# A sandwich of attention and feed-forward: where the low weight slice, the first norm chain and the first loads stand

## What was changed

The loops of `prepare` are written out, and groups 8 and 9, which the rolled loops made beyond the end, are left out. The first loads of attention come after the stores of the sixth group (j = 5), not after those of the fourth. The low part of the weight slice goes from GpSimd at step 2 to VectorE at step 18 of each head. In the last head the steps of the norm chain are set anew, and the test of the low weights ("cut") goes from step 33 to 28, ahead of the first moments on VectorE.

```diff
-                for e in range(BATCH):
-                    with sp.Fori(e * QG // 2, (e + 1) * QG // 2) as i:
-                        for u in range(2):
...
-                    if e == 0:
+                for j in range(GROUPS):
+                    u = j % 2
+                    tok = slice(j * GT, (j + 1) * GT)
+                    sp.wait_ge(lo_ready, 3 * (j + 2))
...
+                    if j == QG + 1:
 
                         for u in range(2):
                             sp.wait_ge(stored[u], STORES * 16 * (QG // 2 + 1))
-                        sp.wait_ge(lo_ready, 3 * (QG + 1))
                         load_qk(sp, A, q_dram, k_dram, 0, 0)
                         load_v(sp, A, v_dram, 0, 0)
...
-                        rstd_of(j + 2, u)
+                        if j + 2 < GROUPS:
+                            rstd_of(j + 2, u)
...
-                        xnT_out(j + 1, 1 - u)
+                        if j + 1 < GROUPS:
+                            xnT_out(j + 1, 1 - u)
...
-                        moments(j + 2, u)
+                        if j + 2 < GROUPS:
+                            moments(j + 2, u)
...
-                            if c == 0:
+                            if c == 0 and j + 2 < GROUPS:
                                 dve.wait_ge(t_ready, j + 1)
                                 normalise(j + 2, u)
...
-                        turn(j + 1, 1 - u)
+                        if j + 1 < GROUPS:
+                            turn(j + 1, 1 - u)
...
 NEXT = {name: STEP for STEP, names in {
-    27: ("y_turn", "y_out"), 29: ("project", "attention_moments", "attention_rstd", "attention_normalise"),
-    30: ("add_attention",), 32: ("x1_moments", "x1_rstd", "x1_normalise"), 33: ("cut",), 36: ("n_turn", "n_out", "n_low"), 38: ("y_turn_1", "y_out_1"),
+    27: ("y_turn", "y_out"), 28: ("project", "cut", "attention_moments"), 31: ("attention_rstd", "attention_normalise"),
+    33: ("add_attention", "x1_moments"), 35: ("x1_rstd", "x1_normalise"), 37: ("n_turn", "n_out", "n_low"),
+    39: ("y_turn_1", "y_out_1"),
 }.items() for name in names}
...
-                        if p == 2:
-
-                            pool.wait_ge(w_hi_ready, h + 1)
-                            part = ds(h * (FFN_COLS // HEADS), FFN_COLS // HEADS)
-                            pool.tensor_tensor(W["w_lo"][:, part], w_raw[:, :],
-                                               W["w_hi"][:, part].bitcast(F32), ALU.subtract)\
-                                .then_inc(w_lo_ready, 1)
...
+                        if p == STEPS // 2 - 2:
+
+                            dve.wait_ge(w_hi_ready, h + 1)
+                            part = ds(h * (FFN_COLS // HEADS), FFN_COLS // HEADS)
+                            dve.tensor_tensor(W["w_lo"][:, part], w_raw[:, :], W["w_hi"][:, part].bitcast(F32),
+                                              ALU.subtract).then_inc(w_lo_ready, 1)
```

More of the change, by code:

```diff
@@ L372, in _ @@
                     sp.dma_start(W[n][:, :], s).then_inc(ffn_loaded, 16)
-                for e in range(BATCH):
-                    with sp.Fori(e * QG // 2, (e + 1) * QG // 2) as i:
-                        for u in range(2):
[L376 to L385, removed]
-                    if e == 0:
+                for j in range(GROUPS):
+                    u = j % 2
+                    tok = slice(j * GT, (j + 1) * GT)
+                    sp.wait_ge(lo_ready, 3 * (j + 2))
+                    for c in range(KV):
+                        sp.dma_start(q_dram[0, c * P:(c + 1) * P, tok], qh[u][:, c, :].bitcast(F32))\
+                          .then_inc(stored[u], 16)
+                    sp.dma_start(k_dram[0, :, tok], kh[u][:, :].bitcast(F32)).then_inc(stored[u], 16)
+                    sp.dma_start(k_dram[1, :, tok], kl[u][:, :].bitcast(F32)).then_inc(stored[u], 16)
+                    sp.wait_ge(v_ready, j + 1)
+                    sp.dma_start(v_dram[:, :, j * TPG:(j + 1) * TPG, :], vp[u][:, :, :, :]).then_inc(stored[u], 16)
+                    if j == QG + 1:
                         for u in range(2):
                             sp.wait_ge(stored[u], STORES * 16 * (QG // 2 + 1))
-                        sp.wait_ge(lo_ready, 3 * (QG + 1))
                         load_qk(sp, A, q_dram, k_dram, 0, 0)
@@ L428, in _ @@
                 rstd_of(1, 1)
-                with pool.Fori(0, GROUPS // 2) as i:
+                for i in range(GROUPS // 2):
                     for u in range(2):
                         j = 2 * i + u
-                        rstd_of(j + 2, u)
+                        if j + 2 < GROUPS:
+                            rstd_of(j + 2, u)
                         pool.wait_ge(vf_ready, 1 + j + 1)
@@ L454, in _ @@
                 xnT_out(0, 0)
-                with act.Fori(0, GROUPS // 2) as i:
+                for i in range(GROUPS // 2):
                     for u in range(2):
@@ L520, in _ @@
                 dve.wait_ge(x_loaded[1], 16)
-                with dve.Fori(0, GROUPS // 2) as i:
+                for i in range(GROUPS // 2):
                     for u in range(2):
                         j = 2 * i + u
-                        moments(j + 2, u)
+                        if j + 2 < GROUPS:
+                            moments(j + 2, u)
                         dve.wait_ge(hi_ready, 3 * j + 1)
@@ L558, in _ @@
                 turn(0, 0)
-                with pe.Fori(0, GROUPS // 2) as i:
+                for i in range(GROUPS // 2):
                     for u in range(2):
@@ L937, in body @@
                             weigh_sum(job, h)
+                        if last and p == NEXT["cut"]:
+                            dve.wait_ge(cut_noted, HEADS)
+                            dve.tensor_scalar(W["w_cut"][:, :], W["w_cut"][:, :], 0.0, None, ALU.not_equal)\
+                               .then_inc(cut_noted, 1)
+                            dve.wait_ge(cut_noted, HEADS + 1)
+                            dve.reduce_max(F.cut[:, :], W["w_cut"][:, :], AX.X).then_inc(F.cut_found, 1)
+                            dve.wait_ge(F.cut_counted, 1)
+                            dve.tensor_copy(F.cut_count[0:1, 0:1], s_max[2][0:1, 0:1]).then_inc(F.cut_known, 1)
                         if last and p == NEXT["attention_moments"]:
```

## What the kernel has to compute

```python
x = x + layernorm(attention(layernorm(x)))      # x: 2 x 2048 x 128, 8 heads of 128, 2 KV heads
x = x + layernorm(ffn(layernorm(x)))            # 128 -> 512 -> 512 -> 512 -> 128, ternary weights

# attention: keys and values come up from 32 latents per KV head
q = (x @ wq).reshape(B, T, 2, 4, 128)
k = einsum('bkhl,ld->bkhd', (x @ wk_down).reshape(B, T, 2, 32), wk_up)
v = einsum('bkhl,ld->bkhd', (x @ wv_down).reshape(B, T, 2, 32), wv_up)
probs = softmax(causal(einsum('bqhrd,bkhd->bhrqk', q, k) * 128 ** -0.5))
y = einsum('bhrqk,bkhd->bqhrd', probs, v).reshape(B, T, 1024) @ wo
# ffn
h = silu(x @ w1.T * s1) * (x @ w2.T * s2)
h = gelu(h @ h1.T * sh1); h = gelu(h @ h2.T * sh2); return h @ w3.T * s3
```

## The kernel as it stood

| | before |
|---|---|
| median of 3 runs | 893.94 us |
| profiled execution, its own time | 891.19 us |
| its span | 889.1 us |
| TensorE busy (matmul) | 835.7 us, 94% |
| VectorE busy | 642.3 us, 72% |
| ScalarE busy | 553.9 us, 62% |
| GpSimd busy | 654.1 us, 74% |
| mean granted TensorE clock | 0.971 of full speed |

### Its profile

One profiled execution on the slowest core, in us unless ns is written; L12 is line 12 of the kernel. 1 busy time (PEld: TensorE's weight loads), 2 busy tenths in 40 slices (PEclk: granted clock), 3 DMA queues, 4 the chain that ended last, 5 costly groups with the idle time before them and its releaser, 6 DMA issues. The chain is left out here.

```text
span 889.1 us, 13763 instructions
## 1 busy us (share of the span) xinstructions
PE 835.7 (94%) x4474; PEld 601.2 (68%) x4474; DVE 642.3 (72%) x1728; ACT 553.9 (62%) x1005; POOL 654.1 (74%) x504
## 2 busy tenths in 40 slices
PE   5857999999999999999999999999978999999995
PEld 4434767677677677676767767767656788787764
DVE  7957677777777777777777777777754778777765
ACT  2531666666666666666665666666545777777874
POOL 3630989899898898999989989889962344443332
PEclk9975999999999999999999999999998999999998
DMA  5578230420303303133042130331001010100000
GB/s 149 178 223 279 78 90 1 107 66 24 91 22 85 90 18 90 32 75 90 1 106 58 33 91 17 90 80 59 1 1 48 24 36 12 36 25 13 13 13 25
DMA packets 25204, 57.11 MB, mean 64 GB/s; under 512 B 4656, under 2 KB 13872, under 8 KB 21808
## 3 DMA queue, kind: packets, MB, share of 16 engines
q1 hardware_dynamic: 25136, 56.25, 23.4%
HBM read 37.32 MB, written 14.20 MB: 58 GB/s over the span
## 5 line engine op out<-in xcount | busy, mean ns | idle before, releaser
L743 POOL TENSOR_TENSOR rest<-prob 128x896 f16<-128x896 f32 (+2 forms) x315 | 504.8, 1633 | 60.7 <-ACT prob L844 60.7
L844 ACT ACTIVATE prob<-s_t 128x512 f32<-128x512 f32 (+1 forms) x576 | 303.3, 575 | 184.3 <-PE s_t L1001 99.8
L891 DVE TENSOR_REDUCE mpart<-s_max 128x1 f32<-128x512 f32 x384 | 261.2, 690 | 105.9 <-PE s_max L987 102.3
L987 PE MATMUL s_max<-ks,qs 96*128 96x512 f32 (+3 forms) x640 | 281.9, 449 | 5.0 <-DVEq L879 4.9
L1042 PE MATMUL acc<-prob,vs 128*99 128x512 bf16 (+3 forms) x640 | 225.1, 357 | 5.3 <-DVE rest L743 3.1
L1044 PE MATMUL acc<-rest,vs 128*99 128x512 f16 (+3 forms) x640 | 215.1, 347 | 0.0
L1001 PE MATMUL s_t<-qs,ks 128*128 128x512 f32 (+3 forms) x640 | 202.0, 389 | 0.0
L887 DVE CUSTOM_DVE_ANT_0 s_max<-s_max,mask_q 128x128 f32<-128x128 f32 (+3 forms) x256 | 125.9, 497 | 32.2 <-PE s_max L987 30.9
L987 PEld LDWEIGHTS s_max<-ks,qs 96*128 96x128 f32 x640 | 124.6, 196 | 29.3 <-issue 5.0
L1001 PEld LDWEIGHTS s_t<-qs,ks 128*128 128x128 f32 x640 | 121.6, 195 | 10.0 <-ACT prob L844 0.4
L1042 PEld LDWEIGHTS acc<-prob,vs 128*99 128x99 bf16 x640 | 80.3, 126 | 46.5 <-issue 12.1
(11 more groups left out here) (147 smaller groups left out, 960.5 us busy)
## 6 DMA issues: line engine op xcount, KB each, us to landing
ks<-k_parts SPq DMA_DIRECT2D x48, 256.0 KB, 6.3
qs<-q_parts SPq DMA_DIRECT2D x46, 256.0 KB, 4.1
vs<-v_parts SPq DMA_DIRECT2D x16, 396.0 KB, 5.0
q_parts<-qh SPq DMA_DIRECT2D x16, 256.0 KB, 2.2
q_parts<-ql SPq DMA_DIRECT2D x2, 2048.0 KB, 14.7
ql<-y_lat SPq DMA_DIRECT2D x8, 512.0 KB, 3.0
ffn_w_raw<-in_ffn_w SPq DMA_DIRECT2D x8, 352.0 KB, 3.0
out<-f_res SPq DMA_DIRECT2D x7, 256.0 KB, 2.3
```

The source lines that it names most:

```text
L743: eng.tensor_tensor(rest[n][:, 0:width], prob[n][:, 0:width], prob[n][:, :].bitcast(BF16)[:, 1::2][:, 0:width], ALU.subtract).then_inc(don ...
L844: act.activation(prob[k % NP_BUF][:, at:at + width], s_t[n % ST_BANKS][:, 0:width], ACT.Exp, scale=ESCALE).then_inc(exp_done, 1)
L891: dve.reduce_max(found, scores, AX.X).then_inc(max_done, 1)
L987: pe.matmul(bank[:, 0:width], qs[e][0:SROWS, q:q + P], ks[e][0:SROWS, c * GT:c * GT + width], start=True, stop=True).then_inc(smax_ready, 1)
```

## A guess before measuring

The prediction took two idle stretches of TensorE, in the first stage and the last head, to carry the change. Its sum was 893.9 - 9 - 5 + 0.5 = 880.4 us, given as 880.5 us, range 876 to 886.

## On the chip

Faster: a run takes 1.4% less time than it did.

The changed kernel takes 881.76 us (median of 4 runs, 880.07 to 884.39), against 894.10 us (893.29 to 895.35) for the kernel before: a ratio of 0.9863, 95% interval 0.9834 to 0.9893. Timed again beside other kernels it took 881.32 us against 892.09 us, a ratio of 0.9881 (0.9865 to 0.9896). Its profiled execution took 880.07 us with a span of 878.2 us, 10.9 us less than before (889.1).

A forecast was written before the change was run, and what follows sets the result against it.

The forecast's parts named there:

- The first stage, forecast at 9 us less: Before the first scores: loads behind the sixth group's stores end the copy's 10.10 us wait; scores start near 62.5, not 71.41.
- VectorE sets the pace behind the first scores, and the low clock stays: Just behind the first scores: VectorE paces the scores, and TensorE's low clock is expected there as before; no size given.
- The last head, forecast at 5 us less: End of the last head: spread norm chain and early test remove most of 8.5 us of waits and slower matmuls; some returns.
- The heads between, forecast at 0.5 us more: Middle heads: GpSimd's 1.7 us less buys nothing, VectorE's 1 us more per head fits its waits; 0.5 us lost over eight.
- The way to the other side, 898 us: Mid-head score-bank waits lose 1 us per head, late loads hold the first scores, gains fall to 4 us: about 898 us.

## Looking back

### Why the prediction was right

The forecast was 880.5 us with a range of 876 to 886; 881.76 us was measured, 12.3 us less than before. Its two gains, 9 and 5 us, were right in place and near in size; its one loss, 0.5 us, was too small and for the wrong reason. The main cause of the gain is the order of SyncE's loads and stores in the first stage: with everything of that stage changed and nothing else the kernel took 883.18 us (ratio 0.9884), and with the loads then put back ahead of the fifth group's stores 890.61 us, so the order carries 7.4 us. The written-out loops without the two groups beyond the end carry 3.3 us more.

**The first stage, forecast at 9 us less.** Right in mechanism. The loads no longer stand ahead of the fifth group's stores, the seventh group's copy no longer waits 10.1 us, and the stage ends by SyncE's row of issues. It brought 7.9 us in the trace: the copy ran at 49.67 us, not at the 48.6 forecast, and SyncE was done at 62.5, not 61.5. In all eight profiles the first scores came 1.0 us after the end of SyncE's last issue of the stage, early or late. The Trainium skill states in DMA: Bandwidth & Descriptors, section Queues, rings and completion order, that each DMA engine takes the descriptors of a ring in their order. The trace agrees: before, the last of the fifth group's stores landed 5.8 us after its issue, behind the loads, and 2.6 us after it in the changed kernel; these stores, issued from 48.11 us on, held the copy until 57.04, and with only the loads moved back they held it 9.46 us again. The other part of the delay is the issue itself, which came at 48.11 us before and at 45.03 us in the changed kernel.

**VectorE sets the pace behind the first scores, and the low clock stays.** Right for the first 14 us: from 72 to 78 us of the changed kernel VectorE was busy 5.86 of 6.00 us and TensorE's granted clock was 0.50 of full, its level of 1.2 GHz, after TensorE had stood idle from 57 to 63 us. TensorE shows as busy there too (5.87 us), but its weight loads waited 4.5 us in all for VectorE between 63.4 and 78 us. From 78 to 84 us VectorE was busy only 2.81 us and TensorE 5.97, still at 0.50: there TensorE itself, at the low clock, sets the pace. It was 0.50 between 72 and 90 us before too.

**The last head, forecast at 5 us less.** Right in size: 5.3 us in the trace. The test waits for nothing now, and the one long wait for a rest became shorter ones of 1.86, 1.28 and 0.34 us, with 1.20 us for the second norm. So more of the waits came back than the forecast had it: in sum they fell from 6.9 us (3.09, 2.91, and 0.9 for a copy of the sums) to 4.7, only 2.2 us. The clock makes up the rest in this profile. In the 37 us before the last stage of the kernel before it was granted at 0.91, in the same part of the changed kernel at 1.00, which is 0.09 x 37 = 3.3 us as an estimate, where the forecast had counted 2.5. This split is not fixed, though. In the second profile of the changed kernel, and in the one with the slice back on GpSimd, the clock fell after the stop of 1.86 us and was 0.95 over these 37 us, while the wait of 1.28 us was gone; the stretch from step 20 to the last stage took 39.19 and 39.63 us, against 39.13 with the clock full. So TensorE at the low clock used up a wait that it would else have had, and the gain of some 5 us is that of waits and clock together. With the chain and the test alone changed, the stretch took 39.60 us in place of 44.39 and the kernel 886.59 us.

**The heads between, forecast at 0.5 us more.** This term was sized too small, and its reason was not the right one. The forecast weighed the work: 1 us on VectorE per head, to be taken up by its waits. That work took 1.35 us and was indeed taken up: with the slice still on VectorE, but the next head's loads issued ahead of the next slice's load, seven heads took 507.10 us, against 506.99 before. What the forecast left out is that SyncE waits for the slice's low part before it issues the next head's loads. With the low part at step 18 they go out 1.5 us before step 20, not 7.8 us before it, and are needed six steps after it. They land just in time or late: TensorE waited for k in two heads of the changed kernel's profile and in three of its second one, and seven heads took 1.7 and 2.8 us longer than before. With the slice back on GpSimd the kernel took 879.28 us (ratio 0.9843, 0.9827 to 0.9860). Against 0.9881 (0.9865 to 0.9896) of the changed kernel timed again that is clear, against 0.9863 (0.9834 to 0.9893) of its first timing it is not.

**The way to the other side, 898 us.** It named late loads at the first scores and waits for score banks. The first came near and cost nothing that shows: in the second profile of the changed kernel the last thing that the first scores waited for was k, but they started at 65.05 us, 1.0 us after the end of SyncE's last issue, as in every other profile. Waits for score banks didn't come in the heads between.

**What stays open.** Alone, the first stage brought 10.7 us and the last head 7.3 us by the medians, 18.0 us in sum. Together, with the slice on GpSimd, they brought 14.6 us, by the medians as well. The traces show 7.8 and 4.8 us, 12.6 in sum, and 13.1 us between the spans for both together. Profiles of the same code differ by as much as the gap: with the old first stage the first scores came at 71.41 us in one profile and at 73.63 in another, with the new one between 63.50 and 65.22, and the last stage, which no edit touches, took between 208.69 and 211.47 us. The profiled execution of the kernel before (891.19 us) lies 2.7 us under the median of 893.86 that these medians are set against. Differences of under 3 us between two such medians can't be put down to a line.

### What to carry to other kernels

In a queue that issues in program order, a transfer that nobody waits for yet can hold one that an engine needs now: put stores that free a buffer ahead of loads for the next stage, as far as those loads still come in time. When an operation moves, look for every semaphore that it raises and at what stands behind that wait in a queue, not only at the engine that does the work. An idle stretch of TensorE costs more than its length where the granted clock falls behind it and the work that follows is TensorE's own: after the two waits of about 3 us the clock was 0.57 over 4 us each. Shorter stops are no sure way around it, as the same stop of 1.86 us left the clock full in three profiles and not in two.

### What the runs showed of the hardware

TensorE's clock does not answer to the same stop in the same way each time. Five profiles have the norm chain spread and the test early in the last head, each with a stop of 1.85 or 1.86 us before a product of `prob`; in the changed kernel's, TensorE had been busy without a gap from 640 to 653.05 us before it. In three of them the granted clock stayed at 1.00 behind it; in two, with the slice back on GpSimd and in the changed kernel's second, it was 0.64 and 0.63 over the next 4 us, with products of 0.63 us where 0.39 is usual, and full again soon after.

A subtraction of two SBUF tiles on VectorE is held up while GpSimd does one too. The slice's low part (704 columns) took 1349 to 1665 ns on VectorE, and rests of 896 columns, two in the last head, between 1083 and 2568 ns. The changed kernel's timelines of GpSimd and VectorE:

```profile
639.25 3.75 POOL L745 TENSOR_TENSOR rest<-prob 128x1024 f16<-128x1024 f32 x2
```

```profile
641.37 2.57 DVE L745 TENSOR_TENSOR rest<-prob 128x896 f16<-128x896 f32 x1 [0.78 <-ACT prob L839]
...
662.17 1.08 DVE L745 TENSOR_TENSOR rest<-prob 128x896 f16<-128x896 f32 x1
```

GpSimd's pair of rests ends at 643.00 us; the rest on VectorE that began at 641.37 ends 0.94 us after that, while the one at 662.17 us, with GpSimd idle from 661.41, takes 1.08 us in all. GpSimd's two rests, which had begun first, keep their time (3.75 us for two). The slice behaves alike: it begins at 117.56 us in head 0 and at 625.94 us in the last, GpSimd's running rests end at 118.17 and 626.85 us, and it ends 0.74 and 0.76 us after them. It works the other way round too:

```profile
657.39 1.69 DVE L745 TENSOR_TENSOR rest<-prob 128x1024 f16<-128x1024 f32 x1
```

```profile
657.97 1.38 POOL L787 TENSOR_TENSOR y_lat<-y_lat,rden 128x128 f32<-128x128 f32 x1
```

GpSimd's product, which takes 0.40 us at 638.89 us, began while VectorE's rest ran and ended 0.27 us after it. So in these rows the one that comes second waits, and its length follows from when the other ends.

The Trainium skill says in SBUF — State Buffer, section Who interferes with whom, that a VectorE instruction with two SBUF inputs contends with a GpSimd instruction that reads SBUF, and that the shared ports are an exclusive lock. The trace agrees, with the 2.57 and 1.08 us above. The Trainium skill gives in VectorE: DVE Perf Modes, section The TRN2 errata — SBUF-src ops pay a fixed extra latency per instruction, (N + 151) / 0.96 ns for an fp32 operation on two tensors. By it 896 columns take an estimated 1091 ns, and the trace has 1083 ns where GpSimd is idle (the output is f16 there, the inputs fp32); 704 columns would take an estimated 891 ns, and the trace has 1349 ns as the least, in both heads looked at beside GpSimd's rests.
